# A fused attention and feed-forward layer: o' added to x ahead of half the work on slab 13, the bias by a diagonal matmul, the second norm by sums and squares, and fewer squares in the QKV stage

## The diff under test

The last 8 squares ahead of QKV are gone, QKV keeps 40, and 24 go into attention, two per tile, with a buffer of their own (`xw`). VectorE adds o' to x in place (`update`), so that routers, slab 13 (the half beside the other one in the last correction's bank), 14 and 15 need neither the column sums nor their term; slab 13 is now parked in z too, with corrections for its LoRA and bias terms. ScalarE evicts 9 units of slab 12 ahead of its wait for the variance, before 3. The first two tiles' z are loaded ahead of the last stores of slab 13. In the last pass the products come ahead of the corrections, the bias is a matmul of diag(deviation) with the bias row copied to all partitions, six banks are used instead of four, and sum and sum of squares come from accumulators of VectorE and ScalarE in place of `bn_stats`; VectorE writes one quarter of y.

```diff
-SQ_QKV = [4] * 8 + [3] * 8
+
+SQ_QKV = [3, 2] * 8
+NSQQ = sum(SQ_QKV)
+SQ_TILES = range(1, 13)
...
-SUMS = list(range(12)) + [13, 12, 14, 15]
-RANK = {h: i for i, h in enumerate(SUMS)}
-GATE_SUM = {1: (13, 2), 3: (13, 3), 5: (12, 0), 7: (12, 1), 9: (12, 2), 11: (12, 3)}
-
-LASTPASS = [("c", 0), ("u", 14, 0), ("c", 1), ("u", 14, 1), ("u", 15, 0), ("u", 15, 1)]
+GATE_SUM = {6: 0, 8: 1, 10: 2, 12: 3}
...
 for _t in range(2, T):
-    LASTPASS += [("c", _t), ("u", 14, _t), ("u", 15, _t)]
+    LASTPASS += [("u", 14, _t), ("u", 15, _t), ("c", _t)]
+
+
+LASTPASS_V = [("u", 14, 0), ("c", 0), ("u", 14, 1), ("c", 1), ("u", 15, 0), ("r", 0),
+              ("u", 15, 1), ("r", 1), ("n", 0), ("y", 0), ("n", 1)]
+for _t in range(2, T):
+    LASTPASS_V += [("u", 14, _t)] + [("n", _t - 1)] * (_t > 2)
+    LASTPASS_V += [("u", 15, _t), ("y", _t - 1), ("c", _t), ("r", _t)]
+LASTPASS_V += [("n", T - 1), ("y", T - 1)]
...
+        def cbank(i):
+
+            j = i % NCB
+            return pS[j // 2][:, j % 2 * 512:j % 2 * 512 + 512] if j < 4 else pN[j - 4]
+
...
-                        g.wait_ge(s_wr.h, 4 * (RANK[h - 2] + 1))
+                        if h - 2 < NDEF:
+                            g.wait_ge(s_wr.h, 4 * (h - 1))
                     for j in range(4):
...
-                for i in range(NSQ):
+                for i in range(NSQQ):
                     if i >= 4:
...
                         g.wait_ge(s_sq.h, i - 3)
                     t, q = i // 4, i % 4
@@ -342,10 +359,16 @@
                         s_vm0.inc(g.memset(bass.AP(mem[f"vm{i}"], 16 + 112 * x,
                                                    [[1024, 128], [256, 4], [36, 4], [1, 4]]), 1.0))
                 g.wait_ge(s_vm0.h, 6)
-                g.wait_ge(s_sq.h, NSQ)
-
-                def rows(a):
-                    for q in range(4):
+                g.wait_ge(s_sq.h, NSQQ)
+
+                def row_xw(n):
+                    i = NSQQ + n
+                    g.wait_ge(s_sq.h, i)
+                    r_xw.issue(g, m["xw"], xr_d[i // 4 * 128:i // 4 * 128 + 128,
+                                                i % 4 * 1024:i % 4 * 1024 + 1024])
+
+                def rows(a, qs):
+                    for q in qs:
                         i = 4 * a + q
                         if i >= 3:
                             g.wait_ge(s_rs.h, i - 2)
@@ -361,11 +384,18 @@
                         s_vm.inc(g.tensor_copy(
                             bass.AP(mem[f"vm{a % 2}"], 144 * x,
                                     [[1024, 128], [256, 4], [36, 4], [1, 4]]), src[:, :, x]))
+                    n = 2 * (a - SQ_TILES[0])
+                    if a in SQ_TILES:
+                        row_xw(n)
                     if a >= 1:
-                        rows(a - 1)
+                        rows(a - 1, (0, 1, 2))
+                    if a in SQ_TILES:
+                        row_xw(n + 1)
+                    if a >= 1:
+                        rows(a - 1, (3,))
...
-                s_b8.inc(g.dma_start(m["brow"][0:1, :], bb_d.unsqueeze(0)), 16)
+                s_b8.inc(g.dma_start(m["brow"], bb_d.unsqueeze(0).to_broadcast([128, D])), 16)
                 load_w(14)
                 load_w(15)
...
                 def load_z(t, q):
                     if t >= 2:
-                        sy.wait_ge(s_y.h, 4 * (t - 2) + q + 1)
+                        if q < 3:
+                            sy.wait_ge(s_y.h, 3 * (t - 2) + q + 1)
+                        else:
+                            sy.wait_ge(s_yv.h, t - 1)
                     n = 1024 if q < 3 else 512
...
+                k2 = UIDX[(13, LAGR)]
+                for k in range(RT * T, k2):
+                    store_z(k)
 
                 sy.wait_ge(s_hte.h, T)
                 for t in range(2):
-                    for q in range(3):
+                    z_stored(sy, UIDX[(13, t)])
+                    for q in range(4):
                         load_z(t, q)
+                for k in range(k2, NEV):
+                    store_z(k)
...
-                def terms(out, t, col, n, start):
-
-                    tok, cols = slice(t * 128, t * 128 + 128), slice(col, col + n)
-                    te.matmul(out, oT[:, tok], WRt[:, cols], start=start, stop=False)
-                    te.matmul(out, hwT[:, tok], m["btb"][:, cols], start=False, stop=False)
...
                 def direct(k):
...
                     h, t = UNITS[k]
                     unit_begin(k)
                     for c in range(NCH):
                         unit_mm(k, c, False)
-                    if k == FIRST[h]:
-                        te.wait_ge(s_wr.h, 4 * (RANK[h] + 1))
-                        te.wait_ge(s_bt.h, 16)
+                    s_g.inc(te.matmul(pF[k % 2][:, 0:HW], hwT[:, t * 128:t * 128 + 128],
+                                      m["btb"][:, h * HW:h * HW + HW], start=False, stop=True))
+
+                def corr(i):
+
+
+                    t, pr = i // NPAIR, i % NPAIR
+                    if i == 0:
+                        te.wait_ge(s_wr.h, 4 * NDEF)
                         te.wait_ge(s_b8.h, 16)
-                    if h == NDIR:
-                        te.wait_ge(s_hte.h, t + 1)
-                    s_g.inc(terms(pF[k % 2][:, 0:HW], t, h * HW, HW, False))
-
-                def corr(i):
-                    t, pr = i // NPAIR, i % NPAIR
-                    bank = pS[(i % 4) // 2][:, (i % 2) * 512:(i % 2) * 512 + 512]
-                    if i >= 4:
-                        te.wait_ge(s_cu.h, i - 3)
+                    if pr == 0:
+                        te.wait_ge(s_dg.h, t + 1)
+                    if i >= NCB:
+                        te.wait_ge(s_cu.h, i - NCB + 1)
+                    tok = slice(t * 128, t * 128 + 128)
                     n = min(512, NDEF * HW - pr * 512)
-                    s_c.inc(terms(bank[:, 0:n], t, pr * 512, n, True))
+                    at_ = pr * 512
+                    te.matmul(cbank(i), hwT[:, tok], m["btb"][:, at_:at_ + 512],
+                              start=True, stop=False)
+                    if n < 512:
+                        te.matmul(cbank(i)[:, 0:n], oT[:, tok], WRt[:, at_:at_ + n],
+                                  start=False, stop=False)
+                    else:
+                        te.matmul(cbank(i), oT[:, tok], WRt[:, at_:at_ + 512],
+                                  start=False, stop=False)
+                    ins = te.matmul(cbank(i), m[f"dg{t % 4}"], m["brow"][:, at_:at_ + 512],
+                                    start=False, stop=True)
+                    s_c.inc(ins)
...
+                    te.wait_ge(s_up.h, 4 * t + 4)
                     if t >= 2:
                         te.wait_ge(s_hw.h, t - 1)
                     for c in range(NCH):
-                        te.matmul(pS[t % 2][:, 0:143], xT[:, t, c, :], arw[:, c, :],
-                                  start=(c == 0), stop=False)
-                    s_hm.inc(te.matmul(pS[t % 2][:, 0:143], oT[:, t * 128:t * 128 + 128],
-                                       m["arR"], start=False, stop=True))
+                        ins = te.matmul(pS[t % 2][:, 0:143], xT[:, t, c, :], arw[:, c, :],
+                                        start=(c == 0), stop=(c == NCH - 1))
+                    s_hm.inc(ins)
...
                 def turn_h(t):
                     te.wait_ge(s_hw.h, t + 1)
                     if t >= 1:
                         te.wait_ge(s_hte.h, t)
-                    else:
-                        te.wait_ge(s_stb.h, 1)
-                    te.matmul(pN[1][:, 0:128], m[f"hb{t % 2}"], idm, start=True, stop=True)
-                    s_ht.inc(te.matmul(pN[1][0:1, 128:256], m["stb"][:, t:t + 1], idm,
-                                       start=True, stop=True))
+                    s_ht.inc(te.matmul(pN[1][:, 0:128], m[f"hb{t % 2}"], idm, start=True,
...
-                    direct(UIDX[(NDIR, t - T + LAGR)])
+                    plain(UIDX[(13, t - T + LAGR)])
                 turn_h(T - 1)
-                for k in range(UIDX[(NDIR, LAGR)], NEV):
-                    direct(k)
+                for k in range(UIDX[(13, LAGR)], NEV):
+                    plain(k)
+                te.wait_ge(s_bt.h, 16)
+                te.wait_ge(s_hte.h, T)
+                te.wait_ge(s_id.h, 16)
                 for what, *of in LASTPASS:
...
-                    for _ in range(SQ_HEAD.get(k, 0)):
-                        square(nsq)
-                        nsq += 1
                 sc.wait_ge(s_bv.h, 16)
                 for t in range(T):
-                    for _ in range(min(SQ_QKV[t], NSQ - nsq)):
+                    for _ in range(SQ_QKV[t]):
                         square(nsq)
...
-                sc.wait_ge(s_sq.h, NSQ)
+                sc.wait_ge(s_sq.h, NSQQ)
...
                         if a >= 1 and P == 7:
                             copy_o(a - 1)
+                        if a in SQ_TILES and P in (0, 5):
+                            square(nsq)
```

(235 more changed lines are left out.)

30 lines of the change are left out of this document (14 added, 16 removed).

## The program it belongs to

```python
x = layernorm(x + attention(x))       # per token: 128x128 scores over features, one k and v head;
                                      # o (128 numbers) is broadcast to the 32 heads
base   = x @ base_W.T + base_b        # 4096 -> 4096
probs  = softmax(x @ router_W.T + router_b)         # 15 logits; top 8 are mapped to 8 experts
h      = einsum('btd,erd->bter', x, A)              # 8 experts x rank 16
lora   = einsum('bter,eor->bto', h * w[..., None], B) * 2
out = layernorm(x + base + lora)
```

## Baseline

| | us |
|---|---|
| measured time, median of 3 (range) | 1459.54 (1443.97 to 1595.12) |
| time of the profiled execution | 1442.92 |
| its span | 1441.4 |
| spans of the 8 cores | 1414.2 to 1441.4 |

### One profiled run, no edit

One profiled execution on the slowest core, in us unless ns is written; L12 is line 12 of the kernel. 1 busy time (PEld: TensorE's weight loads), 2 busy tenths in 40 slices (PEclk: granted clock), 3 DMA queues, 4 the chain that ended last, 5 costly groups with the idle time before them and its releaser, 6 DMA issues.

```text
span 1441.4 us, 29177 instructions; the slowest of 8 cores (1414.2 to 1441.4 us)
## 1 busy us (share of the span) xinstructions
PE 1268.1 (88%) x10896; PEld 962.2 (67%) x10912; DVE 845.2 (59%) x1372; ACT 504.7 (35%) x808; POOL 162.6 (11%) x323
## 2 busy tenths in 40 slices
PE   1299899999979499399999999999699976999996
PEld 1188688888868377267777777777598843556554
DVE  3220246496838441228788878786646537677775
ACT  0011011111101266567777777774011100433434
POOL 4000110111111232211111111021000000000000
PEclk9599999999989799789999999999899987899998
DMA  9999999999999999943545455373700331667665
GB/s 111 97 163 166 172 172 173 150 158 175 164 165 172 162 150 141 141 75 61 90 86 97 83 95 84 53 127 61 130 15 9 71 75 46 205 216 234 208 231 201
DMA packets 96747, 186.82 MB, mean 130 GB/s; under 512 B 15824, under 2 KB 46816, under 8 KB 94432
## 3 DMA queue, kind: packets, MB, share of 16 engines
q0 software_dynamic: 44048, 121.78, 56.0%
q1 hardware_dynamic: 52560, 63.17, 14.5%
HBM read 258.44 MB, written 48.24 MB: 213 GB/s over the span
## 4 chain that ended last, share of the span: by engine, by line
PE 50%; DMA 25%; DVE 7%; another core or an unknown queue 7%; issue 7%; ACT 2%; POOL 1%; SPq 0%; DVEq 0%; ACTq 0%; POOLq 0%
PE pF L470 35%; DMA wqs<-wq 13%; DMA xs<-xr 7%; DVE wqk L803 3%; DMA w<-wt 3%; PE pN L567 3%; PE pS L546 3%; DVE wr L767 3%; PE pS L605 2%; PE pS L485 2%; PE pS L483 2%; DMA zu<-z 2%; PE pS L484 2%; ACT xs L658 1%
## 5 line engine op out<-in xcount | busy, mean ns | idle before, releaser
L470 PE MATMUL pF<-w,xT 128*128 128x256 bf16 x8192 | 955.2, 277 | 109.3 <-DMA w<-wt 66.8
L470 PEld LDWEIGHTS pF<-w,xT 128*128 128x128 bf16 x8192 | 798.5, 99 | 250.5 <-issue 144.3
L683 ACT ACTIVATE p<-pS 128x1024 bf16<-128x1024 f32 x256 | 248.0, 1021 | 101.9 <-PE pS L546 101.9
L654 ACT ACTIVATE zo<-pF 128x256 bf16<-128x256 f32 x224 | 86.0, 384 | 469.1 <-PE pF L470 447.5
L803 DVE TENSOR_REDUCE wqk<-wqs 128x64 bf16<-128x2048 bf16 x64 | 144.3, 2280 | 171.4 <-DMA wqs<-wq 171.4
L767 DVE TENSOR_REDUCE wr<-w 128x64 bf16<-128x2048 bf16 x64 | 232.8, 3654 | 16.8 <-DMA w<-wt 15.5
L658 ACT ACTIVATE xs<-xs 128x1024 bf16<-128x1024 bf16 x64 | 67.6, 1056 | 64.7 <-DMA xs<-xr 63.5
L1022 DVE TENSOR_TENSOR zu<-pS,zu 128x512 bf16<-128x512 f32 (+1 forms) x112 | 70.3, 639 | 32.8 <-DMA zu<-z 31.7
L1025 DVE BATCH_NORM_STATS2 bnt<-zu 128x6 f32<-128x512 bf16 x128 | 86.1, 683 | 1.6
L919 DVE SCALAR_TENSOR_TENSOR xr<-xr,ob 128x1024 bf16<-128x1024 bf16 x64 | 76.4, 1223 | 14.7 <-DMA xr<-xr 14.3
L753 ACT ACTIVATE y<-zu,fcols 128x1024 f32<-128x1024 bf16 x64 | 74.6, 1230 | 11.2 <-DMA y<-y 9.7
(11 more groups left out here) (108 smaller groups left out, 704.5 us busy)
## 6 DMA issues: line engine op xcount, KB each, us to landing
w<-wt POOLq DMA_DIRECT2D x64, 512.0 KB, 14.9
wqs<-wq POOLq DMA_DIRECT2D x64, 512.0 KB, 11.6
y<-y SPq DMA_DIRECT2D x64, 512.0 KB, 6.2
xT<-xt POOLq DMA_DIRECT2D x16, 1024.0 KB, 102.8
xs<-xr POOLq DMA_DIRECT2D x64, 256.0 KB, 5.6
xr<-xr POOLq DMA_DIRECT2D x64, 256.0 KB, 5.1
z<-zo SPq DMA_DIRECT2D x224, 64.0 KB, 7.0
zu<-z SPq DMA_DIRECT2D x48, 256.0 KB, 6.1
```

The source lines that it names most:

```text
L470: ins = te.matmul(pF[k % 2][:, 0:HW], xT[:, t, c, :], W[h % 2][:, c, :], start=(i == 0), stop=(close and i == NCH - 1))
L654: s_ge.inc(sc.activation(m[f"zo{k % n}"], pF[k % 2][:, 0:HW], AF.Copy))
L683: s_ex.inc(sc.activation(m[f"p{Q % 2 * 2 + half}"], pS[half], AF.Exp, scale=SCALE_Q))
```

## Measured

Run time went down by 5.2%.

The kernel took 1366.08 us at the median of 4 runs (1360.59 to 1368.05), its time over the kernel before 0.948, interval 0.942 to 0.954. That ratio is taken from the fast runs alone: of the four runs of the kernel before, 1459.54 and 1595.12 us fell in the chip's slower state, 1443.97 and 1437.00 did not. Run again beside two experiments it took 1362.59 us against 1442.04 for the kernel before on the same chip: 0.9445, interval 0.940 to 0.949.

The account below looks back on a forecast made before the run. The prediction took TensorE to bound the kernel wherever it isn't made to wait. Its terms, 35 + 22 + 36 + 3 - 4 - 2 = 90 us off 1443, gave about 1355 us, range 1335 to 1385.

Parts of the forecast that it names:

- Waits around QKV: Ahead of and behind QKV: TensorE's waits of 19.06 and 23.46 us for ScalarE's squares both go, 35 us won net.
- Squares in attention: In attention: two squares per tile fall into groups without an eviction, with 4 us of loss allowed.
- way to a slower kernel: Attention squares wait for pieces, 4 us lost in each of 16 tiles, 35 around routers, QKV gaining nothing: near 1480; slower 0.01.
- Slabs 12 and 13: Slabs 12, 13 and routers: a 14.28 us eviction wait goes, dropped terms give 7, routers 2; together 22 us won.
- Entry of the last pass: Slab 13's last unit to second tile's last: sums go, z comes earlier, slab 15's load is hidden; 36 us won.
- Steady tiles: Last pass, 13.72 us per tile: units lose two 0.11 us terms each, last correction 0.2 wider; 3 us won in all.
- VectorE, ScalarE and the tail: Last pass: VectorE lighter, ScalarE heavier (near 10 us per tile), neither bounds; the tail, corrections last, costs 2 us.

## Afterwards

### Why the prediction was right in sum, by two wrong terms that offset each other

The change made the kernel 5.2% faster, 1366.1 us against about 1441; 1355 had been forecast, with 1335 to 1385 as the range. That the sum came out is in part luck: two of its terms were wrong, by 33 us in one direction and by 22 in the other. The main cause of the gain is that TensorE, which bounds the kernel, lost waits and slow matmuls behind attention: 24 us around slabs 12 and 13, 29 us at the entry of the last pass and 25 us in its other 13 tiles, 78 us in all. What moving squares of x out of QKV won ahead of attention, it lost in attention: with every square put back where it had been and the rest of the change kept, the kernel took 1364.6 us against 1437.3 for the kernel before on the same chip.

**Waits around QKV: right.** TensorE had waited 19 us ahead of the last unit before QKV and 23 us behind QKV, for ScalarE, which was squaring x. With fewer squares there both waits should go, 35 us net, and the second group of scores came 36 us earlier. TensorE then waited 16 us for the last sum of Wq, where the forecast had left some 7 for all that now ends last. QKV began 15 us earlier all the same (487.6 us, before 502.8), and the stretch from there to the second group of scores gave the other 21.

**Squares in attention: the step that failed.** The forecast allowed 4 us for 24 squares in attention, done in ScalarE's free time between exponentials. The stretch grew by 37 us. Work was not the trouble: with the pieces in other tiles ScalarE did the same 296 us of work there and TensorE waited 1.2 us in all for exponentials. The loads were. In tiles 4, 7 and 10 the first piece was requested on GpSimd's queue right behind four requests for a slab of weights, and landed 17.7 to 18.0 us later instead of 3.9. ScalarE stood 11.3 us ahead of a square that had no data, the exponentials that TensorE needed came right behind it, and TensorE stood behind the exponentials, 10 us each time, with slower matmuls after it. With two of the 24 squares moved to QKV and the other 22 kept out of those tiles attention took 377.8 us instead of 417.4 and the kernel 1323.7 us; with all squares back in QKV and ahead of it attention took 379.2 us and the kernel 1364.6. These two runs, on one chip, are 40.9 us apart: that is what moving the squares wins ahead of attention when none of them waits for its data. The forecast had named this way to a slower kernel, that squares wait for their pieces and hold up exponentials, at 4 us in each of 16 tiles, and gave it no share of the likely case; it came in three tiles, at 10 us of waiting each. The Trainium skill, "DMA: Bandwidth & Descriptors", section "Two DMAs through the same engine are not ordered", says that within one queue of one DMA engine descriptors start in order; the 17.7 us behind a slab's 2 MB and the 3.9 us elsewhere agree with that. Order on the queue isn't all of it: a store a quarter of the piece's size, asked for on SyncE's queue at the same time, took 9.0 us. No run parts the two.

**Slabs 12 and 13: right.** 22 us had been forecast: the wait of 14.3 us for evictions in slab 12, 7 us for the terms that slab 13's units no longer have, 2 for the routers, less a little. 24 were measured. Adding o' to x took 0.6 us per quarter tile and held up one router by 3.4 us. No run took this part by itself.

**Entry of the last pass: right in kind, 7 us too much.** 36 us had been forecast from the waits for z, the parked units that are loaded again, and for the column sums of slab 15; 29 were measured. Asking for z late again made the last pass 8 us longer (and the kernel 11.5), summing the columns of slabs 14 and 15 again 9.4 us (the kernel 9.5). Cheaper terms account for about 6 more, by the trace: 5 units at 0.43 and 3 rounds of corrections at 1.2. Some 5 to 6 of the 29 us are not accounted for. What the forecast left out is a wait of 14.7 us: in the first two tiles the third and fourth quarter of y use the buffers of the first two, so VectorE stood 9.1 and 8.3 us for stores of y ahead of its quarter, and the third tile's corrections stood behind it. That these buffers are its cause is read from the trace and the code; no run took the wait away.

**Steady tiles: wrong size, in the other direction.** The forecast counted terms at 0.11 us per 256 columns and got 0.25 us per tile. A tile fell from 13.72 to 11.63 us. What it missed is that the bias term was a matmul of one row between matmuls of 128 rows: it started 0.31 us after the one ahead of it, and so did the next one, instead of 0.22. As a diagonal matmul of full height the bias does 128 times the arithmetic in less time. With one row again, and nothing else changed, a correction took 0.86 us instead of 0.65, a tile 13.09 instead of 11.63, and the last pass 21 us more. The six banks and the new order therefore have no large part in it. The rest, 0.63 us per tile, is two units at 3.60 instead of 4.03 us, less the wider last correction; each unit lost a one-row matmul too. The 22 us that the forecast missed here paid for most of the 33 that it missed in attention. The Trainium skill, "TensorE: Matmul & The Clock Gate", section "Step-by-step: what each phase is for", says that the time to load weights doesn't depend on their number of rows. The load alone agrees (91 ns with one row, 98 with 128); the price here is that at a passage between heights the load starts 0.31 us behind the start of the matmul ahead, and between full heights together with it.

**VectorE, ScalarE and the tail: right.** Neither engine bounds the pass; the tail grew by 2 us, as forecast.

### What to carry to other kernels

Work put into an engine's free time needs its data there in time too: look at what stands ahead of its load on the same queue, above all in the tiles in which a large load is issued, and at which instructions stand behind it on the engine. Read the distance between starts, not the duration, of small matmuls in a mixed sequence; a term made cheap by few rows can cost more than one of full height. A sum that comes out right can hold two wrong terms: cut both traces at the same milestones and compare part by part. And when one experiment's whole time and its stretch disagree, go by the stretch that the edit changes, over all cores: here the start of QKV alone lay 8 to 12 us apart on the cores of one execution.

### What the runs showed of the hardware that was not expected

A matmul of 1 row by 512 columns between matmuls of 128 rows starts 0.31 us after the one ahead of it, and the next full one 0.31 to 0.32 us later, against 0.22 between full ones: 0.1 us more at each passage, about the 91 to 98 ns that a weight load takes. The records show the load at these passages starting with its own matmul, 0.31 us behind the start of the one ahead, and between full ones with the start of the one ahead. The same price stands in attention of the kernel after, where the sizes of the weights alternate: from a matmul of 256 columns with weights of 128 by 128 to one with weights of 128 by 32 it is 0.20 us, where the next one of the same size starts 0.11 behind; from a matmul of 512 columns with 32 rows back to 128 rows it is 0.32 instead of 0.22. Why the load isn't begun ahead there is not shown.

A piece of 256 KB asked for right behind a slab's four requests landed 17.7 to 18.0 us after its issue, 1.3 to 1.4 us behind the slab's last part, against 3.9 us at the median.

The addition of two bf16 tensors in SBUF, one of them repeated over 8 blocks of 128 contiguous columns, took 0.68 us per 1024 columns (0.6 from start to start, 28 in 16.95 us), where a multiplication of two, one of which was repeated within its rows, took 0.69 us for 512. Which of the differences between the two costs the time was not tried.
